# A two-layer graph network over one adjacency matrix: the opening rounds as direct products, layer 1's first moments on VectorE, b0 added by DMA

### Which function is being tuned?

```python
# x: (16, 1024, 128), adj: (1024, 1024), float32
h = relu(layernorm(x));  x = x + (adj @ (h @ w0) + b0)             # layer 0
h = relu(layernorm(x))                                             # layer 1
for _ in range(5):
    m = adj @ h                                                    # m_in and m_out are the same
    av = concat([m, m], axis=-1)
    u3 = h @ u3_w.T + u3_b
    z = sigmoid(av @ w3_w.T + w3_b + u3)
    r = sigmoid(av @ w4_w.T + w4_b + u3)
    hv = tanh(av @ w5_w.T + w5_b + (r * h @ u5_w.T + u5_b))
    h = (1 - z) * h + z * hv
x = x + h
```

### What was edited?

For the first two rounds (layer 0 of the first group, both slots) the Strassen form is replaced by direct products: each of the four result quarters sums two block products of 12 matmuls in one PSUM bank (96 matmuls a round), and is rounded to m_hi and m_lo from that bank, without evacuations and sums. This needs one more block of the matrix (Y12, from A21), which is kept in the room of rh, so 32 units are transposed, in the order A11, A12, A21, A22 and then the four sums; the last two of these are transposed between the products of the second round. The normalised rows of these two rounds need no sums of blocks. The weights' room moves from nx_hi to rh_hi and rh_lo, and the gates' weights are summed earlier and transposed after the first round. Layer 1's moments of the first group are computed by VectorE, those of later groups stay on GpSimd. b0 is added to x by an accumulating DMA that GpSimd issues, in all groups. The normalised rows of layer 1 for the first group's second slot go to ny, layer 0's buffer, and are made earlier. Three quarters of layer 0's output for the second slot are computed before the first step's products.

```diff
+    DIRECT = ((0, K_A0, K_A1), (2, K_A0, K_A1), (3, K_Y12, K_S4), (1, K_Y12, K_S4))
+    DIRECT_RANK = {0: 0, 2: 1, 3: 2, 1: 3}
...
+        y12 = [rh[:, 2 * half:2 * half + 2, :].rearrange("p q n -> p (q n)").bitcast(F16).rearrange(
+            "p (b n) -> p b n", b=HB) for half in range(2)]
...
+        def direct_bank(g, q):
+            return (ps_a, ps_b, ps_c)[(DIRECT_RANK[q] + g) % 3]
...
+        T_ORDER = (K_A0, K_A1, K_Y12, K_S4, K_S1, K_S2, K_S3, K_B1)
+
+        def t_block(half, k):
+            return y12[half] if k == K_Y12 else (t_hi, t_lo)[half][:, k, :, :]
         T_RANK = {k: n for n, k in enumerate(T_ORDER)}
...
-            return slot == 0 and p > 0
+            return slot == (0 if p > 0 else 1)
...
-                e.wait_ge(wT_done, 1)
-                e.wait_ge(w_lo_done, 1)
-            elif layer == 1:
-                e.wait_ge(prod_done, max(made(g_step(p, 0, 0), k) for k in ks))
-                if part < 2:
-                    e.wait_ge(first_in[0][part], 4 * 16 * (p + 1))
+            elif layer == 1 and slot == 1:
+                e.wait_ge(prod_done, KS * (g_layer(0, 1) + 1))
...
+            def bias_x(p, slot):
+
+                n = n_layer(p, slot)
+                pool.wait_ge(b0_in, 16)
+                pool.wait_ge(y_ready[0], 4 * n + 4)
+                pool.dma_start(xr[n % 4], b0_rows[:, :].unsqueeze(1).to_broadcast([P, 2 * BLOCKS, D]),
+                               accum_op=ALU.add).then_inc(x_biased[slot], 16)
+
...
             scale_weights()
             for slot in range(2):
-                moments(pool, 0, 1, slot)
+                bias_x(0, slot)
             for p in range(1, GROUPS):
-                for layer in range(2):
-                    for slot in range(2):
-                        moments(pool, p, layer, slot)
+                for slot in range(2):
+                    moments(pool, p, 0, slot)
+                for slot in range(2):
+                    bias_x(p, slot)
+                for slot in range(2):
+                    moments(pool, p, 1, slot)
 
...
+            def direct_product(g, q):
+
+                o = direct_bank(g, q)
+                if g == 0 and DIRECT_RANK[q] == 3:
+                    pe.wait_ge(m_lo_done, 1)
+                elif g == 1:
+                    pe.wait_ge(m_lo_done, DIRECT_RANK[q] + 2)
+                batch = q // 2
+                for half, k in enumerate(DIRECT[DIRECT_RANK[q]][1:]):
+                    pe.wait_ge(t_hi_done, HB * (T_RANK[k] + 1))
+                    pe.wait_ge(t_lo_done, HB * (T_RANK[k] + 1))
+                    pe.wait_ge(n_hi_done[0], 4 * g + 2 * batch + 2)
+                    pe.wait_ge(n_lo_done[0], 4 * g + 2 * batch + 2)
+                    for j in range(HB):
+                        for n, (a, b) in enumerate(((ny_hi, 0), (ny_hi, 1), (ny_lo, 0))):
+                            last = nc.tensor.matmul(o[:, :], a[:, 4 * g + q - q % 2 + half, j, :],
+                                                    t_block(b, k)[:, j, :], start=(half == 0 and j == 0 and n == 0),
+                                                    stop=(half == 1 and j == HB - 1 and n == 2))
+                last.then_inc(prod_done, KS - 3 if DIRECT_RANK[q] == 3 else 1)
+
...
             def layer(p, slot):
                 if p == 0 and slot == 0:
                     transpose_rows(K_A0)
                     transpose_rows(K_A1, range(1))
                     pe.wait_ge(top_op, 4)
-                    nc.tensor.matmul(ps_a[:, 0:2 * P], ones[:, :], top_diag[:, :, :].rearrange("p k n -> p (k n)"),
+                    nc.tensor.matmul(ps_c[:, 0:2 * P], ones[:, :], top_diag[:, :, :].rearrange("p k n -> p (k n)"),
                                      start=True, stop=True).then_inc(top_spread, 1)
                     transpose_rows(K_A1, range(1, HB))
+                    direct_product(0, 0)
+                    transpose_rows(K_Y12)
+                    pe.wait_ge(top_ready, 1)
+                    direct_product(0, 2)
                     transpose_rows(K_S4)
-                    transposed(K_A0)
-                    pe.wait_ge(top_ready, 1)
-                    layer_product(0, 0, K_A0)
+                    direct_product(0, 3)
                     transpose_rows(K_S1)
-                    transposed(K_A1)
-                    layer_product(0, 0, K_A1)
+                    direct_product(0, 1)
                     transpose_rows(K_S2)
-                    transposed(K_S1)
-                    layer_product(0, 0, K_S1)
-                    transpose_rows(K_S3)
-                    transposed(K_S2)
-                    layer_product(0, 0, K_S2)
-                    transpose_rows(K_B1)
-                    transposed(K_S3)
-                    layer_product(0, 0, K_S3)
-                    transposed(K_B1)
-                    layer_product(0, 0, K_B1)
-                    layer_product(0, 0, K_S4)
                     transpose_weights()
                 elif p == 0:
-                    layer_product(0, 1, K_A0)
+                    direct_product(1, 0)
                     pe.wait_ge(w_hi_done, 2)
                     pe.wait_ge(w_lo_done, 2)
+                    pe.wait_ge(t_hi_done, HB * (T_RANK[K_S2] + 1))
+                    pe.wait_ge(t_lo_done, HB * (T_RANK[K_S2] + 1))
                     for q in QUARTERS:
                         layer_out(0, 0, q)
-                    rest_of_layer(0, 1)
+                    direct_product(1, 2)
+                    pe.wait_ge(x1_ready, 4)
+                    transpose_rows(K_S3)
+                    direct_product(1, 3)
+                    transpose_rows(K_B1)
+                    direct_product(1, 1)
+                    pe.wait_ge(t_hi_done, (KS + 1) * HB)
+                    pe.wait_ge(t_lo_done, (KS + 1) * HB)
+                    for q in QUARTERS[:3]:
+                        layer_out(0, 1, q)
...
-                    for q in QUARTERS:
+                    for q in QUARTERS[3:] if p == 0 and t == 0 else QUARTERS:
                         layer_out(*before, q)
...
+                if layer == 0 and p == 0:
+                    at = (slice(2 * part, 2 * part + 2), slice(4 * slot + 2 * part, 4 * slot + 2 * part + 2))
+                nc.scalar.activation(dest8[:, at[1], :], rows4[:, at[0], :], ACT.Copy
+                                     ).then_inc(n_hi_done[layer], 2 if layer == 0 and p == 0 else 1)
 
...
-                if q == 2:
+                if g < 2:
+                    if g == 1:
+                        act.wait_ge(l0_done, POS[q] + 1)
+                    act.wait_ge(prod_done, made_direct(g, q))
+                    source = direct_bank(g, q)[:, :]
+                elif q == 2:
...
                     act.wait_ge(top_ready, 1)
                     round_rows(K_A0)
                     round_n(0, 0, 0, 0)
+                    round_rows(K_A1)
                     round_n(0, 0, 0, 1)
-                    round_rows(K_A1)
+                    round_rows(K_Y12)
                     round_rows(K_S4)
-                    round_n(0, 0, 0, 2)
-                    round_n(0, 0, 0, 3)
                     round_weights()
+                    round_m(g, 0)
+                    normalise(0, 0, 1, range(2))
+                    round_m(g, 2)
+                    round_n(0, 0, 1, 0)
                     round_rows(K_S1)
-                    evacuate(g, 0, 0, START_ORDER)
+                    normalise(0, 0, 1, range(2, 4))
+                    round_m(g, 3)
+                    round_n(0, 0, 1, 1)
+                    round_m(g, 1)
                     round_rows(K_S2)
-                    round_rows(K_S3)
-                    evacuate(g, 0, 1, START_ORDER)
-                    round_rows(K_B1)
-                    normalise(0, 0, 1)
-                    evacuate(g, 0, 2, START_ORDER)
-                    round_m(g, 0, START_ORDER)
-                    round_n(0, 0, 1, 0)
-                    round_m(g, 3, START_ORDER)
-                    round_m(g, 2, START_ORDER)
-                    round_n(0, 0, 1, 1)
-                    round_n(0, 0, 1, 2)
-                    round_m(g, 1, START_ORDER)
                     round_turned_weights()
-                    round_n(0, 0, 1, 3)
                     act.wait_ge(bias_done, 1)
                 elif p == 0:
-                    evacuate(g, 0, 0)
-                    evacuate(g, 0, 1, LAYER_ORDER)
-                    evacuate(g, 0, 2, LAYER_ORDER)
-                    round_m(g, 0, LAYER_ORDER)
-                    round_m(g, 3, LAYER_ORDER)
-                    normalise(0, 1, 0)
+                    round_m(g, 0)
+                    round_m(g, 2)
+                    round_rows(K_S3)
+                    normalise(0, 1, 0, range(2))
+                    round_m(g, 3)
                     round_n(0, 1, 0, 0)
+                    round_rows(K_B1)
+                    normalise(0, 1, 0, range(2, 4))
                     round_n(0, 1, 0, 1)
-                    round_m(g, 2, LAYER_ORDER)
```

(162 more changed lines are left out.)

30 lines of the change are left out of this document (8 added, 22 removed).

### What did one profiled run look like?

The page is one execution under the profiler, slowest core; times in us unless marked ns, Lnnn a source line. Parts: engine busy times, 40 slices in busy tenths (PEclk is TensorE's granted clock), DMA queues, the critical chain, the costliest instruction groups (busy, mean ns, idle before and its releaser), DMA issues.

```text
span 1517.6 us, 19926 instructions
## 1 busy us (share of the span) xinstructions
PE 1451.0 (96%) x6951; PEld 672.1 (44%) x6951; DVE 1254.2 (83%) x1697; ACT 947.4 (62%) x1470; POOL 188.3 (12%) x388
## 2 busy tenths in 40 slices
PE   4778999999999999999999999999999999999997
PEld 3433344444444444444444444444444444444443
DVE  8866878788888978888888888888888888887777
ACT  5545566776567666666756755676664765556654
POOL 1312003040202000330022000404021100000000
PEclk9889999999999999999999999999999999999998
DMA  4010423432222343423222333352223132233322
GB/s 184 1 28 11 94 52 60 93 68 49 44 52 52 62 95 60 107 58 67 31 53 70 56 83 60 67 118 53 46 50 84 36 65 53 56 88 68 61 53 80
DMA packets 316626, 97.42 MB, mean 64 GB/s; under 512 B 310256, under 2 KB 311152, under 8 KB 316528
## 3 DMA queue, kind: packets, MB, share of 16 engines
q1 hardware_dynamic: 314800, 95.49, 29.6%
q10 hardware_dynamic: 1728, 0.66, 0.2%
HBM read 13.24 MB, written 8.39 MB: 14 GB/s over the span
## 4 chain that ended last, share of the span: by engine, by line
PE 73%; DVE 16%; ACT 5%; issue 3%; POOL 1%; DMA 1%; ACTq 0%; SPq 0%; DVEq 0%; POOLq 0%
PE ps_a L583 26%; PE ps_c L583 13%; PE ps_b L583 6%; PE ps_u L642 6%; PE ps_u L646 6%; PE ps_u L644 6%; PE ps_v L646 4%; PE ps_v L644 4%; PE ps_v L642 4%; DVE t_lo L1137 1%; ACT ysc L834 1%; DVE ny_lo L1216 1%; DVE rh L1247 1%; DVE rh L1262 1%; DVE stats L1194 1%
## 5 line engine op out<-in xcount | busy, mean ns | idle before, releaser
L583 PE MATMUL ps_a<-t_hi,nx_hi 128*128 128x512 f16 x592 | 226.1, 382 | 14.5 <-DVE m_lo L1252 9.0
L583 PE MATMUL ps_a<-t_lo,nx_hi 128*128 128x512 f16 x592 | 226.1, 382 | 0.0
L583 PE MATMUL ps_a<-t_hi,nx_lo 128*128 128x512 f16 x592 | 226.0, 382 | 0.0
L889 ACT ACTIVATE rh<-ps_v,bias,w_inv 128x512 f32<-128x512 f32 x160 | 123.9, 778 | 86.0 <-PE ps_v L646 86.0
L876 ACT ACTIVATE rh<-ps_a 128x512 f32<-128x512 f32 x144 | 84.9, 590 | 138.5 <-PE ps_a L583 123.8
L885 ACT ACTIVATE m_hi<-rh 128x512 f16<-128x512 f32 x144 | 90.2, 628 | 119.4 <-DVE rh L1247 119.0
L1297 DVE TENSOR_TENSOR rh<-rh,area 128x512 f32<-128x512 f32 x160 | 109.3, 692 | 65.0 <-ACT rh L894 61.5
L328 POOL TENSOR_TENSOR mean<-stats 128x16 f32<-128x16 f32 x16 | 15.8, 987 | 962.2 <-DVE stats L1175 557.1
L894 ACT ACTIVATE rh<-ps_u,bias,w_inv 128x512 f32<-128x512 f32 x160 | 120.2, 774 | 20.7 <-PE ps_u L646 19.2
L1252 DVE SCALAR_TENSOR_TENSOR m_lo<-rh,m_hi 128x512 f16<-128x512 f32 x144 | 98.9, 691 | 41.2 <-ACT m_hi L885 36.0
L902 ACT ACTIVATE area<-ps_u,bias,w_inv 128x512 f32<-128x512 f32 x160 | 122.0, 771 | 16.9 <-PE ps_u L646 16.9
(11 more groups left out here) (181 smaller groups left out, 3113.6 us busy)
## 6 DMA issues: line engine op xcount, KB each, us to landing
xr<-in_x_dram SPq DMA_DIRECT2D x6, 1024.0 KB, 5.2
out_dram<-xr SPq DMA_DIRECT2D x6, 1024.0 KB, 4.1
area<-in_adj_dram SPq DMA_DIRECT2D x8, 512.0 KB, 8.4
nx_hi<-s SPq DMA_TRANSPOSE x128, 2.4
nx_lo<-s SPq DMA_TRANSPOSE x128, 2.5
area<-in_x_dram SPq DMA_DIRECT2D x2, 1024.0 KB, 5.4
nx_hi<-h_hi SPq DMA_TRANSPOSE x96, 2.4
nx_lo<-h_lo SPq DMA_TRANSPOSE x96, 2.5
```

The costliest lines, as they stand in the source:

```text
L583: last = nc.tensor.matmul(o[:, :], a[:, PLACE[k], j, :], b[:, k, j, :], start=(opens and j == 0 and n == 0), stop=(j == HB - 1 and n == 2) ...
L889: nc.scalar.activation(cand[:, q, :], V_BANK[q][:, :], ACT.Tanh, bias=bias[:, BV:BV + 1], scale=w_inv[:, CAND:CAND + 1]).then_inc(cand_rea ...
```

### What were the times without the change?

| | |
|---|---|
| time, median of 3 runs | 1518.96 us (1517.28 to 1522.33) |
| profiled execution, its own time | 1519.4 us |
| its span | 1517.6 us |
| TensorE matmul (PE) busy | 1451.0 us (96%) x6951 |
| VectorE (DVE) busy | 1254.2 us (83%) x1697 |
| ScalarE (ACT) busy | 947.4 us (62%) x1470 |
| GpSimd (POOL) busy | 188.3 us (12%) x388 |
| mean granted clock of TensorE | 0.987 |

### What was expected?

TensorE was taken to bound all but the opening, where at most 40 us could be won. Terms of 28.6 us less 6.5 us of added TensorE work left 22 us: 1497 us, range 1483 to 1511 us.

### Faster or slower?

The edit saved 1.5% of the run time.

| | before | after |
|---|---|---|
| time, median | 1518.99 us (4 runs, 1517.28 to 1522.33) | 1496.42 us (4 runs, 1495.36 to 1497.04) |
| ratio after to before | | 0.985, 95% interval 0.9838 to 0.9863 |
| profiled execution, span | 1517.6 us | 1493.6 us |
| mean granted clock | 0.987 | 0.990 |

The kernel became 22.6 us faster, 1.5%. First the page after: busy time of each engine, and TensorE's busy tenths in 40 slices.

What follows compares the result with a forecast made beforehand.

Steps and rivals of the forecast that it cites:

- fewer operations: Opening, ahead of the first rounds: less work on the chain of waits gives about 6 us.
- added TensorE work: Opening direct rounds: 24 more matmuls (5.2 us) and 16 transposes cost about 6.5 us, subtracted from the gain.
- the three other parts: Opening: layer 1's moments 10 us, b0's addition 4.6 us, TensorE's wait for m_lo 8 us.
- The step that gave the moments 10 us: Layer 1, between statistics and normalisation: 8.0 us on GpSimd becomes about 3 us on VectorE, twice, so 10 us.
- The step that gave b0's addition 4.6 us: Opening: adding b0 takes 2.29 us, twice, counted as 4.6 us won.
- The step that gave the second norm's place 8 us: Layer 1's second norm no longer waits for the first step's products; TensorE's 9.0 us m_lo wait loses 8.
- The way to the other side: 1 MB accumulating DMAs delay later groups, 8 times some 3 us; with 6 us TensorE work, near 1528 us; slower 0.06.

### Why was the prediction right in its total, and its terms were not?

**The time.** 1497 us was forecast and 1496.42 us measured. The total was right by luck, through two errors that cancel: the opening rounds were taken at about nothing (6 us of fewer operations less 6.5 us of added TensorE work) and are worth 13.1 us, and the three other parts were taken at 22.6 us and are worth 8.9 us.

**The main cause.** In the kernel before, VectorE set the length of the stretch from 22.5 us, where the matrix's scale is ready, to the first sum of layer 0 (VectorE adding the first slot's output to x): it was busy 50.78 of 58.8 us there. The kernel became faster mainly because the direct rounds take work from VectorE in that stretch. With the direct rounds and the new order of the transposes alone (moments, b0 and the second norm as before) the kernel took 1505.29 us against 1518.43, 13.1 us less, and the stretch fell to 43.4 us, with the 93.2 us behind it unchanged. VectorE was busy 10.0 us less in it: the sums of normalised rows, half of the roundings of rows and the sums of m are gone, and four units of t_lo are put off behind it. When 16 additions (10.0 us) that nothing reads were put on VectorE in the changed kernel, in the places of that work, 6.9 us of time came back (1503.35 us) and the first sum started 7.5 us later.

The rest of the 13.1 us, some 6 us, shows as idle time of VectorE: 8.0 us of the stretch before, 2.6 us with the rounds alone, 1.9 us in the kernel with the 16 additions. What removed it is less sure. Before, VectorE waits 4.7 us for m_hi, the high part of the first round's result, which ScalarE rounds behind 16 normalisations of 6.3 us in one piece; in the changed kernel these are split in two, with rounding between. Timelines before, of ACT and of VectorE (start, length):

```profile
57.86 6.26 ACT L834 ACTIVATE ysc<-xr,shift,rstd 128x128 f32<-128x128 f32 x16 [0.18 <-POOL shift L355]
```

```profile
65.16 0.69 DVE L1252 SCALAR_TENSOR_TENSOR m_lo<-rh,m_hi 128x512 f16<-128x512 f32 x1 [4.72 <-ACT m_hi L885]
```

That the split is the reason was read from the traces and not tried by itself, and the direct products were not tried without the new order of the transposes. What the rest is not was shown: moving the third evacuation ahead of the normalisations in the kernel before left the time alone (ratio 1.0001), although TensorE's stop of 5.7 us at that place went; TensorE then stopped 5.1 us one block later, and VectorE waited 6.1 us for m_hi.

**The step that priced "fewer operations" at 6 us.** Under-sized, and the largest miss: they brought 13.1 us, with the added matmuls already paid. The price should have come from VectorE's busy time in the stretch (50.78 of 58.8 us) and from what of it goes (10.0 us). The same step subtracted 6.5 us for added TensorE work, though TensorE had 14.4 us of idle time in that stretch before. What that work cost was not measured by itself. A further 24 matmuls (5.2 us) on top of the changed kernel cost 1.6 us: the 12 in the first round put the first sum 2.2 us later, since TensorE is by then busy without a break from 27.5 to 86.1 us, and the others mostly fell into its next wait (4.9 to 3.1 us).

**The step that gave the moments 10 us.** Right mechanism, over-sized: with them back on GpSimd the kernel takes 1502.99 us, 6.6 us more. The step took 8 us on GpSimd less 3 us on VectorE, twice. VectorE needs 4.8 us for one set and not 3, for 23 small operations, most of which need the result before; GpSimd needed 7.2 and 9.2 us in that run, so the two differences are 6.8 us together. The Trainium skill, page "VectorE: DVE Perf Modes", section "The TRN2 errata — SBUF-src ops pay a fixed extra latency per instruction", says that an operation of VectorE with its source in SBUF pays a fixed cost per instruction, which weighs most on small operands. The trace agrees: an operation of 128x16 elements takes 0.17 to 0.18 us, and one of 128x512, 32 times as many, takes 0.68 us.

**The step that gave b0's addition 4.6 us.** Half right: with it back on VectorE the kernel takes 1498.96 us, 2.5 us more. The second slot's addition (2.21 us) came off the chain of waits, the first slot's was replaced by a DMA that lands 1.4 us after VectorE is ready for it.

**The step that gave the second norm's place 8 us, by the 9.0 us wait for m_lo (the low part of a round's result).** The place was worth something, but for another reason: with the norm back in its old buffer (nx) and its old order the kernel takes 1502.01 us, 5.6 us more, but TensorE's wait for m_lo is 4.8 us there and 4.9 us in the changed kernel. That wait lies at the start of the first step and follows the first slot's norm; it is already down from 9.0 to 3.3 us with the direct rounds alone. What the place buys is a normalisation of the second slot that starts 8.7 us earlier (112.6 to 103.9 us).

**The sum.** Adding the three parts as if they were independent also counted too much: one by one they cost 6.6, 2.5 and 5.6 us to undo, together 14.7, all three at once 8.9. In the old order ScalarE's normalisation of the second slot stands behind the gates' sigmoids and starts at 115.9 us with all three undone; the moments are ready at 114.9 us then, so it does not matter there that they are late.

**The way to the other side.** That the accumulating DMAs would hold up later groups did not happen, though each takes 12.3 to 17.6 us: from the start of TensorE's unbroken run (150.25 us) to the end the changed kernel takes as long as the kernel before (1343.35 against 1343.07 us), with six of the eight DMAs in it, and VectorE waits for a DMA of b0 once in the whole run, 1.4 us. The 1528 us of that way do not follow from its terms: 24 and 6 us on the kernel before give 1549 us, and on the forecast, which has the 6 us already, 1527 us.

### What carries over to other kernels?

Price an operation by the engine that bounds the stretch in which it stands: here TensorE is 96% busy over the span, yet VectorE set the length of the opening, and a form with 24 more matmuls (5.2 us of TensorE) and 10.0 us less of VectorE's work made the kernel 13.1 us faster. Once that is done the other engine can be the next limit, as TensorE is busy 40.18 of 42.4 us there now. A long idle time of the main engine at one place need not be the cause. Before moving what ends it, look whether another engine's queue would be waiting a little further on. Terms of one chain are to be summed only after asking whether each still counts when the others are gone.

### What did the hardware show that was not expected?

The accumulating DMA of 1 MB, issued by GpSimd with 512-byte rows, is slow here. Its line in the trace after (eight of them):

```profile
DMA to landing us min/median/max: 12.3/14.1/17.6
```

A plain load of the same size lands in 5.3 us in the same run. The Trainium skill, page "DMA: Bandwidth & Descriptors", section "Anatomy of one DMA — SWDGE (gpsimd) path", gives about 2.0 us plus the bytes over 436e3 per us for a DMA of GpSimd, an estimate of 4.4 us for this one; the trace does not agree for an accumulating DMA of this shape, and the trace decides.

Some of GpSimd's small operations take ten times as long as their like. Timeline of POOL after (start, length):

```profile
37.53 0.22 POOL L363 TENSOR_TENSOR newton<-rstd 128x16 f32<-128x16 f32 x1
...
38.83 2.21 POOL L363 TENSOR_TENSOR newton<-rstd 128x16 f32<-128x16 f32 x1
```

Two more of 2.44 and 2.21 us follow before 51 us. All three stand on the chain of waits ahead of the first DMA of b0, which GpSimd issues at 52.50 us and for which VectorE then waits 1.4 us. No run here shows their cause.
